# Halves of 16 bits for sequence 1's attended values, a third pair of banks from tile 6, and a new order of calls

## The diff under test

Sequence 1 now takes its attended values from halves too, with tiles and semaphores of its own for each split sequence; `exp` of sequence 3 waits for the split of sequence 1 and no longer for its products. The third pair of banks joins from tile 6 on in place of tile 8. The last addition of tiles 0 and 1 of sequence 3 is made by VectorE with `finish`, and no longer by GpSimd. The calls of all engines are reordered. The core of the diff:

```diff
+        SPLIT = (1, 2)
...
-        THIRD_FROM = 8
+        THIRD_FROM = 6
...
-        probs_hi = sb("probs_hi", [P, J, S], fp16)
-        probs_lo = sb("probs_lo", [P, J, S], fp16)
-        u_hi = sb("u_hi", [P, J, D + 4], fp16)
-        u_lo = sb("u_lo", [P, J, D + 4], fp16)
+        probs_hi = {b: sb(f"probs_hi{b}", [P, J, S], fp16) for b in SPLIT}
+        probs_lo = {b: sb(f"probs_lo{b}", [P, J, S], fp16) for b in SPLIT}
+        u_hi = {b: sb(f"u_hi{b}", [P, J, D + 4], fp16) for b in SPLIT}
+        u_lo = {b: sb(f"u_lo{b}", [P, J, D + 4], fp16) for b in SPLIT}
...
             def attend(b, s):
-                if s == 0 and b == SPLIT:
-                    pe.wait_ge(u_split, 1)
-                    pe.wait_ge(probs_split, J // 2)
+                if s == 0 and b in SPLIT:
+                    pe.wait_ge(u_split[b], 1)
+                    pe.wait_ge(probs_split[b], J // 2)
                 elif s == 0:
                     pe.wait_ge(exp_done, (b + 1) * J // 2)
                 if s % 2 == 0:
@@ -581,9 +582,9 @@
 
                         pe.wait_ge(h2_done, (b - 1) * 2 + 1 + s // 2)
                 o = ps_o[s // 2][:, (s % 2) * O_STEP:(s % 2) * O_STEP + D + 1]
-                if b == SPLIT:
+                if b in SPLIT:
                     for t in range(J):
-                        for n, (p, u) in enumerate(((probs_hi, u_hi), (probs_hi, u_lo), (probs_lo, u_hi))):
+                        for n, (p, u) in enumerate(((probs_hi[b], u_hi[b]), (probs_hi[b], u_lo[b]), (probs_lo[b], u_hi[b]))):
                             last = nc.tensor.matmul(o, p[:, t, s * P:(s + 1) * P], u[:, t, 0:D + 1],
                                                     start=(t == 0 and n == 0), stop=(t == J - 1 and n == 2))
                     last.then_inc(o_mm, 1)
...
@@ -699,15 +700,17 @@
             turn_u1(1)
             scores_first(0)
             scores_first(1)
-            spread_weight_max()
+            spread_bias_max()
             project(1)
             scores_first(2)
             scores_first(3)
-            spread_bias_max()
+            spread_weight_max()
+            scores(1, 0)
+            turn_u1(2)
+            scores(1, 1)
+            scores(1, 2)
             centre_gate()
-            scores(1, 0)
-            scores(1, 1)
-            turn_u1(2)
+            scores(1, 3)
             attend(0, 0)
             attend(0, 1)
             attend(0, 2)
@@ -715,80 +718,78 @@
             project(2)
             turn_h2(0, 0)
             turn_h2(0, 1)
-            scores(1, 2)
-            scores(1, 3)
             centre_experts(1)
+            scores(2, 0)
+            turn_u1(3)
+            scores(2, 1)
             gate(0)
-            turn_u1(3)
-            scores(2, 0)
-            scores(2, 1)
             attend(1, 0)
             attend(1, 1)
             attend(1, 2)
+            project(3)
             attend(1, 3)
-            turn_combine(0)
             scores(2, 2)
             scores(2, 3)
+            experts(0, 0, 0)
+            turn_combine(0)
+            experts(0, 0, 1)
             bias_rows(0)
-            project(3)
-            experts(0, 0, 0)
-            experts(0, 0, 1)
+            scores(3, 0)
+            scores(3, 1)
             turn_h2(1, 0)
             turn_h2(1, 1)
-            scores(3, 0)
-            scores(3, 1)
+            experts(0, 1, 1)
+            scores(3, 2)
+            scores(3, 3)
             experts(0, 1, 0)
-            scores(3, 2)
             gate(1)
-            scores(3, 3)
-            experts(0, 1, 1)
-            experts(0, 2, 0)
+            experts(0, 2, 1)
             attend(2, 0)
             attend(2, 1)
+            experts(0, 2, 0)
             attend(2, 2)
             attend(2, 3)
+            attend(3, 0)
+            experts(0, 3, 1)
+            attend(3, 1)
+            attend(3, 2)
+            attend(3, 3)
+            turn_combine(1)
             experts(0, 3, 0)
-            attend(3, 0)
-            attend(3, 1)
-            turn_combine(1)
-            attend(3, 2)
             bias_rows(1)
-            attend(3, 3)
-            experts(0, 2, 1)
+            experts(1, 0, 1)
+            experts(1, 1, 1)
             turn_h2(2, 0)
             turn_h2(2, 1)
-            experts(1, 0, 0)
             turn_h2(3, 0)
             turn_h2(3, 1)
-            experts(0, 3, 1)
+            experts(1, 2, 1)
+            experts(1, 0, 0)
             experts(1, 1, 0)
             gate(2)
             gate(3)
-            experts(1, 0, 1)
-            experts(1, 1, 1)
-            experts(1, 2, 1)
-            experts(1, 2, 0)
             experts(1, 3, 1)
-            experts(1, 3, 0)
             experts(2, 0, 1)
             experts(2, 1, 1)
+            experts(2, 2, 1)
+            experts(1, 2, 0)
+            experts(1, 3, 0)
+            experts(2, 0, 0)
             turn_combine(2)
-            experts(2, 2, 1)
             bias_rows(2)
-            experts(2, 0, 0)
+            experts(2, 3, 1)
             experts(2, 1, 0)
             experts(2, 2, 0)
-            experts(2, 3, 1)
+            experts(3, 0, 1)
+            experts(3, 1, 1)
             turn_combine(3)
-            experts(3, 0, 1)
+            experts(2, 3, 0)
             bias_rows(3)
-            experts(2, 3, 0)
-            experts(3, 1, 1)
+            experts(3, 2, 1)
             experts(3, 0, 0)
-            experts(3, 2, 1)
+            experts(3, 3, 1)
             experts(3, 1, 0)
             experts(3, 2, 0)
-            experts(3, 3, 1)
             experts(3, 3, 0)
             sum_odd(3, 2)
             sum_odd(3, 3)
...
-                if pair == 0 and b >= 2:
+                if b >= 2 and b - 2 in SPLIT:
+                    act.wait_ge(probs_split[b - 2], pair + 1)
+                elif pair == 0 and b >= 2:
                     act.wait_ge(o_mm, (b - 1) * J)
...
             tanh(1, 0)
             tanh(1, 1)
+            exp(1, 0)
             u1_hi(2)
+            tanh(1, 2)
+            tanh(1, 3)
+            exp(1, 1)
             norm_1(3)
-            experts_hi(0)
             p_hi(2)
             h2_hi(0)
-            tanh(1, 2)
-            tanh(1, 3)
-            exp(1, 0)
-            exp(1, 1)
-            gate_exp(0)
+            experts_hi(0)
+            u1_hi(3)
             experts_hi(1)
             tanh(2, 0)
+            gate_exp(0)
             tanh(2, 1)
             exp(2, 0)
-            u1_hi(3)
-            combine_out(0)
+            p_hi(3)
             tanh(2, 2)
             tanh(2, 3)
-            p_hi(3)
+            combine_out(0)
             exp(2, 1)
-            h2_hi(1)
+            y_out(0, 0)
             tanh(3, 0)
             tanh(3, 1)
-            y_out(0, 0)
-            exp(3, 0)
-            gate_exp(1)
+            h2_hi(1)
             y_out(0, 1)
             tanh(3, 2)
             tanh(3, 3)
+            exp(3, 0)
...
-            split_attn()
             stats_1(3)
             aggregate_1(3)
+            split_attn()
+            measure_bias()
+            u1_lo(1)
+            shift_1(3)
             measure_experts()
-            u1_lo(1)
-            measure_bias()
+            scale_bias()
+            p_lo(1)
             make_scales()
-            shift_1(3)
-            p_lo(1)
             split_gate()
             scale_gam()
-            scale_bias()
-            u1_lo(2)
             invert_sums(0, 0)
             residual(0, 0)
+            u1_lo(2)
             invert_sums(0, 1)
             residual(0, 1)
             stats_2(0)
+            p_lo(2)
             aggregate_2(0)
             h2_lo(0)
-            p_lo(2)
+            u1_lo(3)
             routing(0, 1)
             routing(0, 2)
             routing(0, 3)
             routing(0, 4)
             routing(0, 5)
             routing(0, 6)
-            routing(0, 7)
+            invert_sums(1, 0)
             softmax_sum(0)
             softmax_inv(0)
+            routing(0, 7)
             routing(0, 8)
             routing(0, 9)
             routing(0, 10)
             routing(0, 11)
             routing(0, 12)
             routing(0, 13)
+            invert_sums(1, 1)
             combine_weights(0, 1)
             combine_weights(0, 2)
             combine_weights(0, 3)
             combine_weights(0, 4)
             combine_weights(0, 5)
-            invert_sums(1, 0)
             residual(1, 0)
-            invert_sums(1, 1)
+            p_lo(3)
             residual(1, 1)
-            u1_lo(3)
+            start_acc(0)
+            add_expert(0, 0, 0)
+            add_expert(0, 0, 1)
...
             add_expert(3, 2, 3)
             add_expert(3, 3, 2)
+            finish(3, 0, 2)
             add_expert(3, 3, 3)
             finish_from_bank(3, 2)
             finish_from_bank(3, 3)
...
-            def split_u():
+            def split_u(b):
 
                 pool.wait_ge(consts_made, 1)
-                pool.wait_ge(u1_done[SPLIT], J)
```

(189 more changed lines are left out.)

## What the kernel has to compute

```python
h = relu(causal_conv2(fake_quant(emb)[x], fake_quant(conv)))     # 512 tokens x 128
u = layernorm(h)
s = tanh((u @ attention_weights) @ u.T)                           # 512 x 512 per sequence
h = h + softmax(s) @ u                                            # the attended values
v = layernorm(h)
p = softmax(v @ gate_w + mean(ins @ rmod_w))                      # 8 experts
combine = top-2 of p
out = h + sum_e combine[:, e] * (gam[e] * (v @ expert_w[e] + expert_b[e]) + bet[e])
```

## The kernel as it stood

| | |
|---|---|
| time, median of 3 runs | 83.02 us (82.93 to 83.03) |
| the profiled execution's own time | 83.06 us |
| its span | 81.0 us (cores 80.3 to 81.0) |
| TensorE matmuls, busy | 73.6 us (91%) |
| VectorE | 67.1 us (83%) |
| ScalarE | 58.1 us (72%) |
| GpSimd | 51.7 us (64%) |
| chain of waits, by engine | PE 71%, DVE 12%, issue 4%, ACT 4%, POOL 3% |

### One profiled run, no edit

The page is one execution under the profiler, slowest core; times in us unless marked ns, Lnnn a source line. Parts: engine busy times, 40 slices in busy tenths (PEclk is TensorE's granted clock), DMA queues, the critical chain, the costliest instruction groups (busy, mean ns, idle before and its releaser), DMA issues.

```text
span 81.0 us, 1849 instructions; the slowest of 8 cores (80.3 to 81.0 us)
## 1 busy us (share of the span) xinstructions
PE 73.6 (91%) x541; PEld 49.2 (61%) x541; DVE 67.1 (83%) x317; ACT 58.1 (72%) x139; POOL 51.7 (64%) x109
## 2 busy tenths in 40 slices
PE   4998997999999999999999999999869999999700
PEld 3686996485549965698354598987424434446600
DVE  4859899879873679688997999999999989999900
ACT  1819627997899989999799995109779894996000
POOL 5584048508504856177979739650998899999950
PEclk9999999999999999999999999999999999999999
DMA  0239600000000000000000000000000300000333
GB/s 10 59 68 288 174 12 0 0 0 4 0 0 0 4 8 0 0 0 0 0 0 0 4 8 0 0 0 0 0 8 0 129 0 4 0 0 0 129 131 128
DMA packets 3493, 2.37 MB, mean 29 GB/s; under 512 B 494, under 2 KB 3100, under 8 KB 3484
## 3 DMA queue, kind: packets, MB, share of 16 engines
q1 hardware_dynamic: 3450, 2.25, 9.1%
q10 hardware_dynamic: 34, 0.01, 0.0%
HBM read 1.21 MB, written 1.05 MB: 28 GB/s over the span
## 4 chain that ended last, share of the span: by engine, by line
PE 71%; DVE 12%; issue 4%; ACT 4%; POOL 3%; POOLq 2%; ACTq 0%
PE ps_o L593 13%; PE ps_s L566 10%; PE ps_y L670 9%; DVE acc L1327 7%; PE ps_b L393 5%; PE ps_s L544 4%; PE ps_o L587 3%; PE ps_a L528 3%; PE ps_a L553 3%; PE ps_s L670 3%; PE ps_o L513 2%; PE ps_o L492 2%; PE ps_y L482 2%; PE ps_b L610 2%; POOL half_sums L1720 2%
## 5 line engine op out<-in xcount | busy, mean ns | idle before, releaser
L1327 DVE SCALAR_TENSOR_TENSOR acc<-ps_y,combine_y,acc 128x128 f32<-128x128 f32 x36 | 12.4, 345 | 0.6 <-PE ps_y L670 0.4
L917 ACT ACTIVATE y_odd<-ps_y,combine_y 128x128 f32<-128x128 f32 x36 | 10.3, 377 | 2.7 <-PE ps_y L670 2.4
L593 PEld LDWEIGHTS ps_o<-u,probs 128*128 128x128 f32 x96 | 11.3, 192 | 0.4 <-ACT probs L890 0.2
L593 PE MATMUL ps_o<-u,probs 128*128 128x129 f32 x96 | 11.5, 276 | 0.0
L1720 POOL TENSOR_TENSOR half_sums<-y_odd 128x512 f32<-128x512 f32 x7 | 8.9, 1271 | 0.0
L890 ACT ACTIVATE probs<-th 128x1024 f32<-128x1024 f32 x8 | 8.4, 1056 | 0.1
L880 ACT ACTIVATE th<-ps_s,unscale 128x512 f32<-128x512 f32 x12 | 7.8, 689 | 0.4 <-PE ps_s L566 0.4
L670 PE MATMUL ps_y<-expert_hi,h2T_hi 128*128 128x512 f16 x18 | 6.8, 380 | 0.6 <-ACT y_odd L917 0.6
L1327 DVE SCALAR_TENSOR_TENSOR acc<-ps_s,combine_y,acc 128x128 f32<-128x128 f32 x20 | 6.9, 345 | 0.1
L1672 POOL TENSOR_TENSOR rstd<-var,minus_half 128x4 f32<-128x4 f32 x4 | 4.1, 1017 | 4.5 <-DVE var L1173 4.3
L670 PE MATMUL ps_y<-expert_lo,h2T_hi 128*128 128x512 f16 x18 | 6.8, 379 | 0.0
(11 more groups left out here) (283 smaller groups left out, 215.9 us busy)
## 6 DMA issues: line engine op xcount, KB each, us to landing
out_dram<-out_sb SPq DMA_DIRECT2D x3, 256.0 KB, 2.1
expert_w<-in_L_ffn_expert_w_dram SPq DMA_DIRECT2D x1, 512.0 KB, 4.1
beta_w<-in_L_ffn_beta_w_dram SPq DMA_DIRECT2D x1, 512.0 KB, 5.3
out_dram<-out_sb SPq DMA_DIRECT2D x2, 128.0 KB, 2.1
attn_w<-n_attention_weights_dram SPq DMA_DIRECT2D x1, 64.0 KB, 3.0
emb<-in_L_tok_emb_weight_dram SPq DMA_DIRECT2D x1, 56.0 KB
conv<-n_L_tok_conv_weight_dram ACTq DMA_DIRECT2D x1, 1.0 KB
emb<-in_L_tok_emb_weight_dram SPq DMA_DIRECT2D x1, 6.5 KB
```

The lines of the kernel that those rows point to most:

```text
L593: last = nc.tensor.matmul(o, probs[b % 2][:, t, s * P:(s + 1) * P], u1[b][:, t, 0:D + 1], start=(t == 0), stop=(t == J - 1))
L917: last = nc.scalar.activation(y_odd[i // 2 % 4][:, i % 2, n, :], y, ACT.Copy, scale=combine_y[b][:, j, HE + n:HE + n + 1])
L1327: nc.vector.scalar_tensor_tensor(acc[b][:, j, :], y_slot(b, j)[0][0][:, e * D:(e + 1) * D], combine_y[b][:, j, e:e + 1], acc[b][:, j, :], ...
```

## Timing with the edit

The edit hardly moved the run time (+0.20%).

| | before | after |
|---|---|---|
| time, median of 20 runs each | 82.98 us | 83.16 us (83.06 to 83.44) |
| ratio to before, 95% interval | | 1.0020 (1.0013 to 1.0027) |
| span of the profiled execution | 81.0 us | 81.3 us |
| TensorE matmuls / VectorE / GpSimd busy | 73.6 / 67.1 / 51.7 us | 73.0 / 68.0 / 58.6 us |
| VectorE's last operation ends | 76.84 us | 78.82 us |

The account below looks back on a forecast made before the run. TensorE and VectorE together bound the kernel up to 57 us, then VectorE, with VectorE and then GpSimd setting the end. Sum: 83.0 - 0.3 - 0.8 + 0.5 = 82.4 us, range 81.3 to 83.6 us.

Parts of the forecast that it names:

- The bound, TensorE and VectorE together up to 57 us, VectorE from there: From 34 to 57 us TensorE is busy 23.00 us and VectorE 21.37; from 57 to 68 us VectorE 10.75 of 11.
- The cheaper products: Sequence 1's attended values on TensorE: 2.73 us from halves against 3.58 in full precision; 0.85 us less, about 0.3 counted.
- One of GpSimd's last additions moved to VectorE: At the kernel's end, GpSimd's pair takes 1.40 us; moving one addition gains 0.7 to 0.9 us, VectorE's end growing roughly 0.3.
- the earlier odd halves: Odd halves made earlier, allowed by the third pair of banks and new order; said to help the 0.7 to 0.9 us gain.
- The gate scale, and with it the routing: GpSimd splits sequence 1's exponentials ahead of sequence 0's gate scale, putting it about 1.8 us later; cost 0.5 us.
- The strongest way to the other side: Sequence 0's later routing holds back its combine weights; VectorE idles again, 2 us against at most 1.1 gained: 83.9 us.

## Looking back

### Why the prediction was wrong

It said 82.4 us, in a range of 81.3 to 83.6 us, faster with a chance of 0.63; the measured time, 83.16 us against 82.98 us before, lies in the range, but the change went the other way. Main cause of the measured outcome: one routing operation of VectorE, 32 elements with both inputs in SBUF, stood still for 0.98 us (it took 1.18 us in place of 0.20 us) while GpSimd made the second low half of the expert weights, and VectorE had little idle time left to make that good. With that one GpSimd call moved behind the probabilities of sequence 0 the operation took 0.20 us again and the kernel 82.39 us, by the ratios 0.75 us less than the change and 0.7% less than before (ratio 0.9930, interval 0.9911 to 0.9948). Without the stall the change would have been faster. Two steps of the prediction failed: it had no term for this stall, and its largest gain, 0.8 us for the addition moved away from GpSimd's end, was not there.

- **The bound, TensorE and VectorE together up to 57 us, VectorE from there: right.** After the change VectorE is busy for 10.96 of the 11 us from 57 to 68 us, and TensorE idles for 1.66 us of them.
- **The cheaper products, 0.85 us less on TensorE, of which I counted 0.3 us: the size fits.** With sequence 1 in full precision again and the calls in their new order, the kernel took 83.45 us, so the split gives 0.3 to 0.4 us. That includes what it does for the release of sequence 3's exponentials, so the share of the cheaper products alone is not shown.
- **One of GpSimd's last additions moved to VectorE, for 0.7 to 0.9 us: wrong, it gives nothing.** Moved alone in the kernel before, the addition left the time at 82.99 against 83.05 us; put back on GpSimd in the new order, with the stall removed, it left it at 82.31 against 82.39 us. I read GpSimd's 1.40 us at the end as a cost that could be lifted out. But the addition needs GpSimd's own sums, ready at 76.86 us; on VectorE it waits for them and holds up three operations behind it. VectorE then ended at 78.49 us, and the last two stores were issued by 78.91 us, as in the kernel before (78.92 us). Whether the earlier odd halves gave something is not shown; no run separates them.
- **The gate scale, and with it the routing, about 1.8 us later, for 0.5 us: the delay is too small, and the reason is another.** The routing starts 2.5 us later (35.35 against 32.83 us). I put that down to GpSimd's splitting, yet without that splitting it started at 35.56 us: the statistics come at 33.4 to 33.6 us either way. With the front of the old order on every engine it started at 32.84 us. In the new front TensorE makes two more tiles of scores, 1.3 us, ahead of sequence 0's attended values, which start 1.9 us later; that this is the larger part of the delay is read from the trace and not tested alone. What the delay costs by itself no run shows.
- **Missing altogether: the stall.** I took GpSimd's new place in time as a question of what it delivers when, and not of what VectorE does beside it. In the kernel before the fifth routing operation, at 33.75 us, fell into an idle time of GpSimd (32.72 to 34.34 us); after the change it falls on the second of two GpSimd operations of 1.16 us. The Trainium skill, SBUF — State Buffer, "SBUF: two separate sides", has the rule: a VectorE operation with two SBUF inputs and a GpSimd operation that reads SBUF share an exclusive lock; the one that starts first has it for the whole instruction, and the other "fully blocks". The trace agrees: VectorE's operation ended at 37.44 us, GpSimd's at 37.37 us. In the kernel before, an added GpSimd addition of 1.81 us at the same place stretched the same operation from 0.20 to 0.81 us, to GpSimd's end.
- **The strongest way to the other side** was named as the later routing that VectorE can't make good, at 83.9 us. That VectorE can't make its delay good was so: its end moved by 2.0 us, from 76.84 to 78.82 us. That it idles again for the combine weights was not: from 34 to 68 us it was idle for 2.1 us, against 1.9 us before. And the time rose by 0.2 us only: before, the last two stores came behind GpSimd's end (78.06 us) and were issued by 78.92 us; after, they were issued by 79.18 us.

The kernel without the stall beats the one before by some 0.6 us (0.7%). The split gave 0.3 to 0.4 us where it was measured, with the stall in place. If it gives as much without the stall, the rest lies in the order of the calls and the banks; no run separates those. The order of before in front of the new rest took 84.72 us, so they couldn't be taken apart at that place. That the kernel without the stall took 82.39 us, just the 82.4 us of the forecast, is luck: the forecast reached it with 0.8 us that were not there.

### What to carry to other kernels

Where VectorE is the bound, look at the longest duration of each of its lines, and not at its waits alone: a stall on GpSimd counts as busy time and no wait shows it. Before GpSimd's work is moved or added, check which VectorE operations with two SBUF inputs it will run beside, and put it beside those that read PSUM. And moving a last operation to another engine saves nothing if it has to wait there for its input from the first. Which end counts is seen at the stores that follow it.

### What the runs showed of the hardware

A small VectorE operation stands still just as a large one does. In the kernel after an operation on 4 elements a partition, again with both inputs in SBUF, took 0.55 us against 0.14 to 0.16 us in the kernel before, and ended at 20.49 us, when GpSimd's subtraction ended at 20.47 us. VectorE, then GpSimd:

```profile
19.94 0.55 DVE L1179 SCALAR_TENSOR_TENSOR shift<-mv,rstd 128x4 f32<-128x4 f32 x1
```

```profile
19.28 1.19 POOL L1640 TENSOR_TENSOR u_lo<-u,u_hi 128x528 f16<-128x528 f32 x1
```

In the stalls of 4 and 32 elements (kernel after) and of 256 elements (kernel before with the last addition on VectorE) VectorE ended 0.02, 0.07 and 0.29 us behind GpSimd; undisturbed, these operations take some 0.15, 0.20 and 0.42 us. Each time it ended its own duration less 0.13 us behind GpSimd.

How much of a stall reaches the end depends on the slack behind it: 0.61 us cost 0.27 us in the kernel before, and 0.98 us taken away gave 0.75 us in the kernel after.
